# Quantising the weights of two feed-forward layers inside the expert loop of an earlier layer

## The chip, the cores and the metric

The kernel runs on one core of a Trainium2 chip. The metric is device time in microseconds (us). The program passes one activation (2 x 1024 tokens of 256 numbers, kept on chip as 16 tiles of 128 tokens) through eight layers, each a block of its own: all engines meet at its end.

## The reference

The eight layers are attention, mixture of experts, selective scan, feed-forward, test-time training, feed-forward, attention, mixture of experts, each with a norm ahead and a residual behind. The change touches the second, fourth and sixth. What they compute, cut to what matters:

```python
# layer 2, mixture0: 8 experts, 2 per token, and a shared expert
top_p, top_i = jax.lax.top_k(jax.nn.softmax(logits), 2)
top_p = top_p / top_p.sum(-1, keepdims=True)
out = shared(x) + sum_over_chosen(top_p * (silu(x @ ew1.T) * (x @ ew3.T)) @ ew2.T)

# layer 4, forward1: ternary weights with a scale per group of 64 neighbours
def _ternary_weight(w, group_size):
    wb = w.astype(jnp.bfloat16)
    wg = wb.reshape(-1, group_size)
    scale = jnp.clip(jnp.mean(jnp.abs(wg), axis=-1, keepdims=True), 1e-08, None)
    q = jnp.clip(jnp.round(wg / scale), -1.0, 1.0)
    return (q * scale).reshape(w.shape)
out = rms_norm(square(relu(x @ w1.T))) @ w2.T        # hidden 1024

# layer 6, forward2: ternary weights with one threshold per matrix
def absmean_quant(w):
    scale = jnp.mean(jnp.abs(w))
    return jnp.sign(w) * (jnp.abs(w) >= scale * 0.7)
out = gelu(x @ w1_q.T + b1) @ w2_q.T + b2            # hidden 1024
```

## The kernel before

**Engines and queues.** Each layer is a `Block` with one hand-written program for each engine: TensorE (`pe`), VectorE (`dve`), ScalarE (`act`), GpSimd (`pool`) and SyncE (`sp`, which issues most DMAs, all on one queue). An engine runs its program in order, and semaphores order the engines among each other. There is no scheduler: the order of the code is the order of the work.

**`mixture0`.** The tokens are sorted by expert into 39 blocks of 128 rows in DRAM (`m0_xe_rows`): GpSimd scatters the 16 token tiles twice (32 indirect DMAs), SP takes the blocks back one by one (`take(j)`, a ring of 8 tiles `xe`), and SP stores each block's answer (`store(j)`). The work runs in 55 units: the shared expert on tiles 0 to 10, then the 39 blocks (units 11 to 49), then the shared expert on tiles 11 to 15. In loop step u TensorE does `gate_up(u)`, `turn_x` of the next block (transposes of its rows, which wait for the load that `take` issued), `down(u-2)` and `turn_h(u-1)`; ScalarE does `silu(u)` and two copies out of PSUM; VectorE does `hidden(u)` (line 1061) and `result(u-2)` (line 1073 for a block). SP's list for block j is `take(j)`, then `store(j-4)`, which waits for that block's `result`: so `take(j+1)` is issued only behind that store. At the end GpSimd gathers the answers back (32 indirect DMAs into `back`, 16 tiles x 2), and VectorE adds them to `x` with their weights (`gathered`).

**`forward1` and `forward2`.** Both use `FeedForward`. The normed activation is turned (`norm_tensor`, `norm_scalar`) and split into three bf16 parts: ScalarE makes the first and second (`split_scalar`), GpSimd the differences (`split_pool`: 16 operations of 128x512, lines 1459 and 1454). The loop has 4 channels of 512 tokens and 8 units each: TensorE's `up` (6 matmuls a unit, 4 banks ahead), ScalarE's ReLU or GELU and two conversions, VectorE's `rest_of` and `third_part`, and the down products of the channel before (`downs_after`). ScalarE comes to the loop only when its part of the split is done. In `forward1` GpSimd also squares the hidden values (`f1_sq`).

Weights are quantised at the head of each layer, on VectorE, behind the norm. In `forward1` these are ten operations, most over all 4096 columns of a partition (lines 1679 to 1699); TensorE then turns the 32 blocks of the result (line 1617), and ScalarE copies them into `w1T` and `w2T` (line 1644). In `forward2` VectorE sums absolute values, TensorE adds them over the partitions with a matrix of ones, VectorE compares (lines 2519 to 2532), and then adds `b2` to the 16 tiles of `x` (line 2535).

Of the kernel before, what the change touches and what calls it, by code (L numbers as in the profile page):

```python
# [16 lines left out]
BF16 = mybir.dt.bfloat16  # L17
# [617 lines left out]
XE_RING = 8  # L635
YE_RING = 8


def mixture0(core):
# [3 lines left out]
    with ExitStack() as ctx:  # L643
# [47 lines left out]
        back = sb("m0_back", [P, NT, SELECT, D])  # L691
# [52 lines left out]
        with nc.Block() as block:  # L744
            @block.sync
            def _(sp):
# [14 lines left out]
                load(EXPERTS, 1, shared_in)  # L761
                sp.wait_ge(zeros_ready, 1)
# [40 lines left out]
            def _(pool):  # L803
# [4 lines left out]
                pool.memset(one_row[:, :], 1.0).then_inc(consts, 1)  # L808
                pool.memset(h[:, :, HID:HC * P], 0.0).then_inc(consts, 1)
# [21 lines left out]

                for k in range(YE_RING):
                    pool.wait_ge(ye_out[k], stored_to(k))
                for t in range(NT):
                    for k in range(SELECT):
                        pool.indirect_dma_start(
                            out=back[:, t, k, :], out_offset=None, in_=ye_rows[:, :],
                            in_offset=bass.IndirectOffsetOnAxis(row_i[:, k, t:t + 1], 0),
                            bounds_check=ROWS - 1, oob_is_err=False).then_inc(back_in[t], 16)

            @block.tensor
            def _(pe):
# [60 lines left out]
                def down(u):  # L903
# [5 lines left out]
                    for m, (m0, mw) in enumerate(HID_CHUNKS):  # L909
                        mm = pe.matmul(ps[:, DOWN_BANK + u % 2, 0:D], hT[0:mw, u % 2, m0:m0 + P],  # L910
                                       w2[0:mw, whose, m, :].rearrange("p a n -> p (a n)"), start=m == 0,
                                       stop=m == HC - 1)
                    mm.then_inc(down_done, 1)
# [46 lines left out]
            def _(dve):  # L960
# [103 lines left out]
                def result(u):  # L1064
                    kind, i = units[u]
                    dve.wait_ge(down_done, u + 1)
                    if kind == "shared":
# [7 lines left out]
                def gathered(t):  # L1075
                    dve.wait_ge(back_in[t], 16 * SELECT)
                    for k in range(SELECT):
                        if k:
                            dve.wait_ge(acc_ready, SELECT * t + k)
                        dve.scalar_tensor_tensor(x[:, t, :], back[:, t, k, :], pair_w[:, k, t:t + 1], x[:, t, :],  # L1080
                                                 ALU.mult, ALU.add).then_inc(acc_ready, 1)

                first_choice()
                for u in range(NU + 2):
                    if u < NU:
                        hidden(u)
                    if u == 0:
# [318 lines left out]
class FeedForward:  # L1406


    def __init__(self, core, ctx, layer, n):
        self.ps, self.x, self.xnT, self.n = core.ps, core.x, core.xnT, n  # L1410
        self.w1T = core.sb(ctx, layer + "_w1T", [P, DC, FF], BF16)
        self.w2T = core.sb(ctx, layer + "_w2T", [P, FC, D], BF16)
# [127 lines left out]
def forward1(core):  # L1540

    nc, ins, ps, x, xnT, ident = core.nc, core.ins, core.ps, core.x, core.xnT, core.ident
    GROUP = 64
    NG = 2 * D * FF // P // GROUP
    HALF = NG // 2
    RMS_EPS = float(np.finfo(np.float32).eps)
    with ExitStack() as ctx:
# [7 lines left out]
        w = sq[:, 0, :, :].rearrange("p m (k e) -> p (m k) e", e=GROUP)  # L1555
        wb = sb("f1_wb", [P, NG, GROUP], BF16)
        total = sb("f1_total", [P, NG])
        mean = sb("f1_mean", [P, NG], BF16)
        scale = sb("f1_scale", [P, NG], BF16)
        limit = sb("f1_limit", [P, 2, NG])  # L1560
        up1 = sb("f1_up1", [P, NG, GROUP], BF16)
        q = sb("f1_q", [P, NG, GROUP], BF16)
# [7 lines left out]
        w_in = core.sem("f1_w_in")  # L1570
        quant = core.sem("f1_quant")
        w_ready = core.sem("f1_w_ready")
# [13 lines left out]
        with nc.Block() as block:  # L1586
            @block.sync
            def _(sp):
                sp.dma_start(w[:, 0:HALF, :].rearrange("p (c g) e -> p c (g e)", c=FC),
                             by_chunk(ins["L1_ffn_W_fc"])).then_inc(w_in, 16)  # L1590
                sp.dma_start(w[:, HALF:NG, :].rearrange("p (c g) e -> p c (g e)", c=DC),
                             by_chunk(ins["L1_ffn_W_proj"])).then_inc(w_in, 16)
                sp.wait_ge(w_in, 32)

# [15 lines left out]
            def _(pe):  # L1610
                norm_tensor(pe, n)
                pe.wait_ge(w_ready, 1)
                for g in range(len(turns) // 4):
# [5 lines left out]
                    turn.then_inc(wturn_done, 1)  # L1619
                pe.wait_ge(f.weights_ready, len(turns) // 4)  # L1620
# [15 lines left out]
            def _(act):  # L1636
                norm_scalar(act, n)
                split_scalar(act, f)
                for g in range(len(turns) // 4):
# [4 lines left out]
                    act.activation(out, ps[:, g % 2, :], ACT.Copy).then_inc(f.weights_ready, 1)  # L1644

# [1812 lines left out]
```

## Time and profile before

| | |
|---|---|
| Median of 3 runs | 2376.75 us (2375.14 to 2376.85) |
| Profiled execution | 2376.08 us |
| Its span in the profile | 2374.4 us, mean granted TensorE clock 0.816 |
| Busy: TensorE matmuls | 1753.4 us (74%) |
| Busy: VectorE | 1451.3 us (61%) |
| Busy: ScalarE | 883.0 us (37%) |
| Busy: GpSimd | 688.8 us (29%) |

The times in rows are those of the profiled execution, in us from the start of its span; 1.7 us of its time lie around the span. The busy shares are means over eight layers with different limits, so a stage is read by itself. A row of a timeline gives the start, the length, engine, line, operation, output <- inputs, how often it runs back to back, and in brackets how long the engine idled ahead of it and what ended that. `mixture0` lies between 490 and 798, `forward1` between 1107 and 1287, `forward2` between 1844 and 1972.

### The profile page before, as it was taken

The numbers are of one execution on the slowest core, as the hardware profiler recorded it, in microseconds if no ns is written. First come the engines' busy times: TensorE is split into PE (matmuls) and PEld (weight loads), VectorE is DVE, ScalarE is ACT, GpSimd is POOL, SyncE is SP. The second block draws the span as 40 slices with busy tenths as digits, with TensorE's granted clock in tenths as the row PEclk, the third lists the DMA queues.
The fourth block names the chain that finished last, engine by engine and source line by source line (L and its number), as shares of the span: only waits on it lengthen the run. The fifth ranks groups of instructions, "written<-read, shape, count | busy, mean of one in ns | idle before, by whom it ended". The sixth has DMA issues, their size and how long they took to land. (4 is left out here: it accounts for less than half of the span.)

```text
span 2374.4 us, 40450 instructions
## 1 busy us (share of the span) xinstructions
PE 1753.4 (74%) x14921; PEld 1226.5 (52%) x14921; DVE 1451.3 (61%) x3650; ACT 883.0 (37%) x1998; POOL 688.8 (29%) x801
## 2 busy tenths in 40 slices
PE   4599999987998336664397878888875497856662
PEld 2344444565776125654165657777764264535442
DVE  4476677341223569999786268888887864462222
ACT  2145655421222143333442145555541471442220
POOL 4211111014002426664631012222210401036884
PEclk9789999978999669998698865555556797867997
DMA  3611020072422112221001710000000100066856
GB/s 104 153 15 35 22 55 2 1 244 93 134 63 70 43 47 77 75 71 54 0 2 31 132 20 2 2 2 2 2 2 0 38 1 25 8 198 156 179 95 157
DMA packets 113247, 143.10 MB, mean 60 GB/s; under 512 B 36663, under 2 KB 93532, under 8 KB 112924
## 3 DMA queue, kind: packets, MB, share of 16 engines
q1 hardware_dynamic: 95516, 111.13, 16.8%
q0 software_dynamic: 15360, 27.28, 5.7%
q8 instruction: 122, 2.00, 0.4%
q10 hardware_dynamic: 2176, 2.10, 0.3%
q14 instruction: 73, 0.60, 0.1%
HBM read 97.42 MB, written 43.02 MB: 59 GB/s over the span
## 5 line engine op out<-in xcount | busy, mean ns | idle before, releaser
L577 DVE TENSOR_REDUCE a_negmax<-ps 128x1 f32<-128x512 f32 (+3 forms) x384 | 207.5, 556 | 82.7 <-PE ps L408 37.7
L543 ACT ACTIVATE a_prob<-ps 128x1024 f32<-128x1024 f32 (+1 forms) x192 | 155.4, 811 | 109.5 <-PE ps L438 71.2
L1228 POOL TENSOR_TENSOR s_drive<-s_size,s_b_wide 128x1024 f32<-128x1024 f32 x64 | 150.7, 2356 | 138.2 <-DVE s_h L1383 70.8
L1985 POOL TENSOR_TENSOR t_k_tok<-t_packed,t_head_w 128x256 f32<-128x256 f32 x128 | 77.4, 626 | 385.2 <-PE ps L2071 339.5
L1283 PE MATMUL ps<-ident,s_part 128*128 128x128 f32 x1024 | 130.3, 281 | 64.8 <-DVE s_part L1391 64.8
L1283 PEld LDWEIGHTS ps<-ident,s_part 128*128 128x128 f32 x1024 | 124.3, 195 | 75.4 <-DVE s_part L1391 70.7
L1383 DVE TENSOR_TENSOR_SCAN s_h<-ps,s_drive 128x1024 f32<-128x1024 f32 x64 | 146.6, 2290 | 2.6 <-POOL s_drive L1228 2.6
L2187 ACT ACTIVATE t_k_wide<-t_kT,t_row_head 128x64 f32<-128x64 f32 x512 | 127.9, 331 | 28.7 <-DVE t_qT L2303 28.7
L97 PE MATMUL ps<-ident,xn 128*128 128x128 f32 x224 | 45.6, 368 | 120.5 <-DVE xn L84 118.8
L405 PE MATMUL ps<-a_k_stack,a_q_stack 96*128 96x512 bf16 (+3 forms) x384 | 131.1, 345 | 4.6 <-DVE a_negmax L577 2.8
L1332 ACT ACTIVATE ps<-s_dt,s_a_neg 128x1024 f32<-128x1024 f32 x64 | 71.6, 1118 | 165.8 <-DVE s_h L1383 156.8
L1061 DVE TENSOR_TENSOR m_h<-m_silu,ps 128x341 f32<-128x341 f32 x55 | 28.3, 514 | 141.9 <-ACT m_silu L943 141.9
L3303 DVE TENSOR_TENSOR m_hT<-m_silu,ps 96x128 f32<-96x128 f32 x64 | 18.1, 283 | 151.9 <-ACT m_silu L3230 151.9
L1511 PE MATMUL ps<-f_xpart,f_w1T 128*128 128x512 bf16 x384 | 93.2, 398 | 20.1 <-DVE f_w2T L2532 11.4
L3111 POOL DMA_INDIRECT acc_rows<-m_ye,m_row_i x64 | 100.7, 1574 | 23.8 <-issue 17.4
L1523 PE MATMUL ps<-f_w2T,f_hpart 128*128 128x256 bf16 x768 | 92.5, 281 | 20.3 <-DVE f_hpart L1494 20.3
L434 PE MATMUL ps<-a_q_stack,a_k_stack 99*128 99x512 bf16 (+3 forms) x384 | 104.0, 332 | 0.8 <-ACT a_q_stack L530 0.7
L97 PEld LDWEIGHTS ps<-ident,xn 128*128 128x128 f32 x224 | 34.8, 190 | 131.2 <-DVE xn L84 125.9
L451 PE MATMUL ps<-a_prob,a_v 128*17 128x256 f32 (+3 forms) x1536 | 100.0, 333 | 2.8 <-DVE a_o L586 2.3
L2071 PE MATMUL ps<-t_g,t_k_tok 128*64 128x8 f32 x1024 | 65.8, 255 | 48.4 <-DVE t_g L2385 48.4
L878 PE MATMUL ps<-m_w,m_xeT 128*128 x312 | 96.8, 452 | 0.0
L1523 PEld LDWEIGHTS ps<-f_w2T,f_hpart 128*128 128x128 bf16 x768 | 76.3, 101 | 36.2 <-DVE f_hpart L1494 22.7
(471 smaller groups left out, 4357.7 us busy)
## 6 DMA issues: line engine op xcount, KB each, us to landing
s_b_wide<-s_b_rows SPq DMA_DIRECT2D x32, 512.0 KB, 3.7
m_w_gu<-L_ffn_gate_up SPq DMA_DIRECT2D x64, 192.0 KB, 3.5
a_parts<-a_part SPq DMA_DIRECT2D x48, 128.0 KB, 2.0
a_q_stack<-a_parts SPq DMA_DIRECT2D x96, 64.0 KB, 2.8
a_k_stack<-a_parts SPq DMA_DIRECT2D x96, 64.0 KB, 2.9
m_w_d<-L_ffn_down SPq DMA_DIRECT2D x64, 96.0 KB, 3.8
m_w<-L_ffn_w13T SPq DMA_DIRECT2D x2, 2728.0 KB
m_xe_rows<-m_zeros SPq DMA_DIRECT2D x13, 384.0 KB, 6.1
```

Of the source, the lines that this page charges most:

```text
L405: mm = pe.matmul(ps[:, bank, 0:w], q_stack[0:SROWS, g % 2, j, b * S + qt * P:b * S + (qt + 1) * P], k_stack[0:SROWS, g % 2, j, b * S + h * ...
L434: mm = pe.matmul(ps[:, bank, q0:CH], k_stack[0:MROWS.stop, g % 2, j, b * S + kb * P:b * S + (kb + 1) * P], q_stack[0:MROWS.stop, g % 2, j, ...
L451: mm = pe.matmul(ps[32 * j:32 * j + VROW, O_BANK, at], v[:, b * TPB + kb, g * QUAD + j, :], prob[:, every % 2, j, at], start=kb + e == 0, ...
L543: act.activation(prob[:, s % 2, i % 2 * 2:i % 2 * 2 + 2, q0:CH], ps[:, bank:bank + 2, q0:CH], ACT.Exp).then_inc(exp_ready, 1)
L577: dve.tensor_reduce(negmax[:, g % 2, r, h, i:i + 1], ps[:, PIECE_BANK + every % 2, 0:w], AX.X, ALU.max, negate=True).then_inc(max_ready, 1)
L878: mm = pe.matmul(ps[:, GU_BANK + 2 * (u % 2) + v, 0:HID], tokens[c], w13[:, whose, c, v * HID:(v + 1) * HID].rearrange("p a n -> p (a n)") ...
L1228: pool.tensor_tensor(drive[:, s % 2, :], dtx[:, c, span(i)], b_wide[:, i % WIDE, :], ALU.mult).then_inc(drive_ready, 1)
L1283: mm = pe.matmul(y_at(t, s % DC), part[:, s % 2, t * P:(t + 1) * P], ident[:, :], start=False, stop=s % PER_B >= PER_B - DC, skip_group_ch ...
L1383: dve.tensor_tensor_scan(h[:, s % 2, :], wide(DECAY_BANK), drive[:, s % 2, :], 0.0, ALU.mult, ALU.add).then_inc(h_ready, 1)
L1523: mm = pe.matmul(f.ps[:, DOWN_BANK + d % 2, 0:D], f.hpart[:, b, ch % 2, m, t * P:(t + 1) * P], f.w2T[:, m, :], start=m == 0 and b == 0, st ...
L2187: act.activation(k_wide[:, m % 2, :, h, :].rearrange("p (b c) t -> p b c t", b=B), k_in, ACT.Copy, scale=con["row_head"][:, h:h + 1]).then ...
L3111: pool.indirect_dma_start(out=acc_rows[a][:, :], out_offset=bass.IndirectOffsetOnAxis(row_i[:, j:j + 1], 0), in_=ye[:, j % YR, :], in_offs ...
```

## The change

All quantising moves into VectorE's program of `mixture0`, between `hidden(u)` and `result(u-2)`, two steps in each loop step from u = 4 on. A new generator `quantised` yields after each step: 56 steps for `forward1` (eight pieces of 512 columns, seven steps each), 8 sums of absolute values, 8 empty steps around one small matmul of TensorE (unit 37) that adds the sums over the partitions, one for the thresholds, and 16 steps for `forward2`'s two matrices. The results stay on chip in two tiles that live from `mixture0` to the end of `forward2`. The raw weights pass through the memory of `back`, which shrinks from 16 tiles to a ring of 8; GpSimd's gather waits until quantising is over, and from tile 8 on for the tile eight earlier. SP loads two pieces ahead of the zeros, six pieces behind the stores of the expert loop (`PIECE_LOADS`), and the two 1 MB matrices of `forward2` behind the store of block 18 (`MATRIX_LOADS`).

`forward1` begins with the turning of the weights, ahead of the norm on TensorE and ScalarE. `forward2` loses its quantising, and the sums with `b2` move from VectorE to GpSimd, behind its splits.

```diff
+BACK_RING = 8
+PIECES, PIECE = 8, WEIGHTS // 8
+def piece_in(sp, qz, ins, i):
+    if i >= 2:
+        sp.wait_ge(qz.step, PIECE_STEPS * (i - 2) + 1)
...
+def matrices_in(sp, qz, ins):
+    sp.wait_ge(qz.step, PIECE_STEPS * (PIECES - 1) + 1)
+    for k, name in enumerate(("L2_ffn_w1T", "L2_ffn_w2T")):
+        sp.dma_start(qz.matrix(k).rearrange("p (c n) -> p c n", c=(DC, FC)[k]),
+                     by_chunk(ins[name])).then_inc(qz.matrix_in, 16)
+def quantised(dve, qz):
+    for i in range(PIECES):
...
+        dve.wait_ge(qz.piece_in[i % 2], 16 * (i // 2 + 1))
+        dve.tensor_copy(qz.wb[:, :, :], raw).then_inc(qz.step, 1)
+        yield
+        dve.tensor_reduce(qz.total[:, :], qz.wb[:, :, :], AX.X, ALU.add, apply_absolute_value=True).then_inc(qz.step, 1)
+        yield
...
+    dve.wait_ge(qz.matrix_in, 32)
+    for k in range(2):
+        for i in range(4):
+            dve.tensor_reduce(qz.part[:, k, i:i + 1], qz.matrix(k)[:, i * PIECE:(i + 1) * PIECE], AX.X, ALU.add,
+                              apply_absolute_value=True).then_inc(qz.step, 1)
+            yield
...
+QUANT_FROM, SIZES_UNIT = 4, 37
+PIECE_LOADS = {0: 2, 1: 3, 4: 4, 8: 5, 11: 6, 15: 7}
+MATRIX_LOADS = 22
 mixture0, sp:
                 load(EXPERTS, 1, shared_in)
+                for i in range(2):
+                    piece_in(sp, qz, ins, i)
...
                     if j >= 4:
                         store(j - 4)
+                    if j in PIECE_LOADS:
+                        piece_in(sp, qz, ins, PIECE_LOADS[j])
+                    if j == MATRIX_LOADS:
+                        matrices_in(sp, qz, ins)
 mixture0, pool:
+                pool.wait_ge(qz.step, ALL_STEPS)
                 for t in range(NT):
+                    if t >= BACK_RING:
+                        pool.wait_ge(acc_ready, SELECT * (t - BACK_RING + 1))
 mixture0, dve:
                 for u in range(NU + 2):
                     if u < NU:
                         hidden(u)
+                    if u >= QUANT_FROM:
+                        for _ in range(2):
+                            next(ahead, None)
 forward1, pe:
-                norm_tensor(pe, n)
-                pe.wait_ge(w_ready, 1)
                 for g in range(len(turns) // 4):
...
+                norm_tensor(pe, n)
 forward2, pool:
                 split_pool(pool, f)
+                pool.wait_ge(w_in, 32)
+                pool.wait_ge(n.xn_ready, NT)
+                for t in range(NT):
+                    pool.tensor_tensor(x[:, t, :], x[:, t, :], b2[:, :], ALU.add).then_inc(b2_in_x, 1)
```

On SP, in the middle of the expert loop, rows of blocks (`m_xe`) and answers (`m_ye`) alternated before:

```order
L776 DMA m_ye_rows<-m_ye 128x256
L772 DMA m_xe<-m_xe_rows 128x256
L776 DMA m_ye_rows<-m_ye 128x256
L772 DMA m_xe<-m_xe_rows 128x256
L776 DMA m_ye_rows<-m_ye 128x256
```

Now, around the store of block 18 (the tile name `m_back` is the memory that the raw matrices pass through):

```order
L910 DMA m_xe<-m_xe_rows 128x256
L914 DMA m_ye_rows<-m_ye 128x256
L698 DMA m_back<-L_ffn_w1T 128x2x1024
L698 DMA m_back<-L_ffn_w2T 128x8x256
L910 DMA m_xe<-m_xe_rows 128x256
L914 DMA m_ye_rows<-m_ye 128x256
```

The two matrices now stand between a store and the load of block 23's rows, on the same queue.

On VectorE, in units 31 and 32, `hidden` (`m_h`) and `result` (`m_ye`) alternated before:

```order
L1061 TENSOR_TENSOR m_h<-m_silu,ps 128x341
L1073 COPY m_ye<-ps 128x256
L1061 TENSOR_TENSOR m_h<-m_silu,ps 128x341
L1073 COPY m_ye<-ps 128x256
```

Now:

```order
L1211 TENSOR_TENSOR m_h<-m_silu,ps 128x341
L734 TENSOR_TENSOR f_ternary<-m_above,f_ternary 128x512
L737 TENSOR_TENSOR f_ternary<-f_ternary,m_scale 128x512
L1226 COPY m_ye<-ps 128x256
L1211 TENSOR_TENSOR m_h<-m_silu,ps 128x341
L743 TENSOR_REDUCE m_size_part<-m_back 128x1 x2
L1226 COPY m_ye<-ps 128x256
```

Two steps stand ahead of each `result`, and the first `m_size_part` waits for the matrices of `matrices_in`.

On ScalarE, at the head of `forward1`, the root of the variance (`f_std`) came first before, and the eight copies of turned weights behind all splits. Now:

```order
L1781 ACTIVATE f_w1T<-ps 128x512 x4
L1781 ACTIVATE f_w2T<-ps 128x512 x4
L105 ACT_TABLE_LOAD
L105 ACTIVATE f_std<-f_mv,eps 128x16
L110 ACTIVATE xnT<-ps 128x2x2x128 x8
L1600 ACTIVATE f_xpart<-xnT 128x2x256 x2
```

The copies and the table load stand ahead of the root.

## Rows read from the trace of the kernel before

**Rows 1.** Windows, all engines (us, busy (instructions) each, clock, DMA share, GB/s)

```profile
560.00:580.00 20.00, 5.93 (x16) 4.44 (x17) 0.42 (x1) 0.88 (x2) 7.95 (x9) 0.57 0.28 92
...
640.00:680.00 40.00, 40.00 (x184) 29.89 (x183) 8.93 (x20) 11.47 (x28) 0.00 (x0) 1.00 0.22 64
...
1120.00:1148.00 28.00, 1.40 (x10) 0.84 (x8) 27.76 (x10) 9.65 (x17) 25.15 (x11) 0.60 0.00 1
```

**Rows 2.** Timeline of VectorE, head of `forward1` (start, us, engine, line)

```profile
1119.35 2.29 DVE L1679 CAST f_wb<-f_sq 128x4096 bf16<-128x4096 f32 x1
...
1129.64 5.31 DVE L1692 TENSOR_TENSOR f_up<-f_wb,f_limit 128x4096 bf16<-128x4096 bf16 x1
```

**Rows 3.** Timeline of GpSimd, head of `forward1`

```profile
1122.85 2.26 POOL L1459 TENSOR_TENSOR xnT<-xnT,f_xpart 128x512 f32<-128x512 f32 x2 [15.63 <-ACT f_xpart L1441]
...
1129.52 1.15 POOL L1454 TENSOR_TENSOR f_xpart<-xnT,f_xpart 128x512 bf16<-128x512 f32 x1
...
1130.63 5.33 POOL L1459 TENSOR_TENSOR xnT<-xnT,f_xpart 128x512 f32<-128x512 f32 x1
```

**Rows 4.** Timeline of ScalarE, head of `forward1`

```profile
1113.55 0.31 ACT L105 ACTIVATE f_std<-f_mv,eps 128x16 f32<-128x16 f32 x1 [5.17 <-DVE f_mv L79]
...
1153.60 1.07 ACT L1644 ACTIVATE f_w1T<-ps 128x512 bf16<-128x512 f32 x2
...
1157.47 1.09 ACT L1644 ACTIVATE f_w2T<-ps 128x512 bf16<-128x512 f32 x2 [0.21 <-PE ps L1617]
...
1161.46 0.60 ACT L1658 ACTIVATE f_relu<-ps 128x512 f32<-128x512 f32 x1 [2.90 <-PE ps L1511]
```

**Rows 5.** Timeline of four engines, head of `forward2`

```profile
1860.07 2.26 POOL L1459 TENSOR_TENSOR xnT<-xnT,f_xpart 128x512 f32<-128x512 f32 x2 [15.56 <-ACT f_xpart L1441]
...
1872.86 15.03 DVE L2535 TENSOR_TENSOR x<-x,f_b 128x256 f32<-128x256 f32 x16
...
1877.80 1.33 POOL L1454 TENSOR_TENSOR f_xpart<-xnT,f_xpart 128x512 bf16<-128x512 f32 x1
...
1883.05 0.63 ACT L1446 ACTIVATE f_xpart<-xnT 128x512 bf16<-128x512 f32 x1 [1.95 <-POOL xnT L1459]
...
1883.69 1.28 ACT L2506 ACT_TABLE_LOAD   x1
...
1884.99 0.69 ACT L2506 ACTIVATE f_h<-ps,f_b 128x512 f32<-128x512 f32 x1
...
1889.07 0.67 ACT L2506 ACTIVATE f_h<-ps,f_b 128x512 f32<-128x512 f32 x1
...
1890.83 0.67 ACT L2506 ACTIVATE f_h<-ps,f_b 128x512 f32<-128x512 f32 x1
...
1902.32 2.79 PE L1523 MATMUL ps<-f_w2T,f_hpart 128*128 128x256 bf16 x24 [2.28 <-DVE f_hpart L1494]
```

**Rows 6.** Timeline of VectorE and TensorE, units 31 and 33

```profile
664.44 0.51 DVE L1061 TENSOR_TENSOR m_h<-m_silu,ps 128x341 f32<-128x341 f32 x1 [2.69 <-ACT m_silu L943]
...
672.04 0.38 PE L890 MATMUL ps<-ident,m_xe 128*128 128x128 f32 x2
```

**Rows 7.** Timeline of the SP queue, unit 31

```profile
666.28 0.43 SPq L772 DMA_DIRECT2D m_xe<-m_xe_rows  x1
```

**Rows 8.** DMA issues of `forward2` (count, KB each, us from issue to landing)

```profile
f_raw<-L_ffn_w2T SPq DMA_DIRECT2D x1, 1024.0 KB, 7.3
...
f_b<-L_ffn_b_cols SPq DMA_DIRECT2D x1, 4.0 KB, 7.1
```

**Rows 9.** Tile m_xe_rows: the scatter (count, ns min/median/max, first and last start)

```profile
L827 POOL DMA_INDIRECT m_xe_rows<-xn,m_row_i x32: 972/973/1197, 529.6 to 569.4; - x32
```

**Rows 10.** Timeline of TensorE, same work after idle times, `forward1`

```profile
1216.76 4.43 PE L1523 MATMUL ps<-f_w2T,f_hpart 128*128 128x256 bf16 x24 [2.23 <-DVE f_hpart L1494]
...
1246.18 2.79 PE L1523 MATMUL ps<-f_w2T,f_hpart 128*128 128x256 bf16 x24 [2.23 <-DVE f_hpart L1494]
```

**Rows 11.** Line 1985: a GpSimd sum of 128x256 (ns min/median/max)

```profile
L1985 POOL TENSOR_TENSOR t_k_tok<-t_packed,t_head_w x128: 622/625/680, 1333.9 to 1750.2; 128x256 f32<-128x256 f32 x128
```

More of the change, by code:

```diff
@@ L635, with __init__, raw, matrix @@
 XE_RING = 8
+BACK_RING = 8
 YE_RING = 8
+FF = 1024
+FC = FF // P
+GROUP = 64
+WEIGHTS = 2 * D * FF // P
+PIECES, PIECE = 8, WEIGHTS // 8
+PIECE_STEPS, ALL_STEPS = 10, 107
+SIZES_AT = PIECE_STEPS * PIECES + 2 * 4 + 1
+class Quantise:
+    def __init__(self, core, ctx, room):
+        self.core, self.ps, self.room = core, core.ps, room
+        groups = PIECE // GROUP
+        self.wb = core.sb(ctx, "m0_wb", [P, groups, GROUP], BF16)
+        self.above = core.sb(ctx, "m0_above", [P, groups, GROUP], BF16)
+        self.total = core.sb(ctx, "m0_total", [P, groups])
+        self.mean = core.sb(ctx, "m0_mean", [P, groups], BF16)
+        self.scale = core.sb(ctx, "m0_scale", [P, groups], BF16)
+        self.limit = core.sb(ctx, "m0_limit", [P, 2, groups])
+        self.ones = core.sb(ctx, "m0_ones_f", [P, P])
+        self.part = core.sb(ctx, "m0_size_part", [P, 2, 4])
+        self.size = core.sb(ctx, "m0_size", [P, 2])
+        self.mean2 = core.sb(ctx, "m0_mean2", [P, 2])
+        self.limit2 = core.sb(ctx, "m0_limit2", [P, 2, 2])
+        self.piece_in = [core.sem(f"m0_piece_in{k}") for k in range(2)]
+        self.matrix_in = core.sem("m0_matrix_in")
+        self.step = core.sem("m0_quant_step")
+        self.ones_ready = core.sem("m0_ones_f_ready")
+        self.mean2_ready = core.sem("m0_mean2_ready")
+    def raw(self, i):
+        return self.room[:, i % 2 * 1024:i % 2 * 1024 + PIECE]
+    def matrix(self, k):
+        return self.room[:, k * WEIGHTS // 2:(k + 1) * WEIGHTS // 2]
@@ new lines, in piece_in @@
+def piece_in(sp, qz, ins, i):
+    if i >= 2:
+        sp.wait_ge(qz.step, PIECE_STEPS * (i - 2) + 1)
+    if i < PIECES // 2:
+        src = by_chunk(ins["L1_ffn_W_fc"])[:, 2 * i:2 * i + 2, :]
+        sp.dma_start(qz.raw(i).rearrange("p (c n) -> p c n", c=2), src).then_inc(qz.piece_in[i % 2], 16)
+    else:
+        j = i - PIECES // 2
+        src = by_chunk(ins["L1_ffn_W_proj"])[:, j // 2, j % 2 * PIECE:(j % 2 + 1) * PIECE]
+        sp.dma_start(qz.raw(i), src).then_inc(qz.piece_in[i % 2], 16)
@@ L912, in down @@
                                        stop=m == HC - 1)
+                    if u == SIZES_UNIT:
+                        pe.wait_ge(qz.ones_ready, 1)
+                        pe.wait_ge(qz.step, SIZES_AT)
+                        mm = pe.matmul(ps[:, DOWN_BANK + u % 2, SIZE_COLS], qz.ones[:, :], qz.size[:, :], start=True, stop=True)
                     mm.then_inc(down_done, 1)
@@ L1079, in gathered @@
                             dve.wait_ge(acc_ready, SELECT * t + k)
-                        dve.scalar_tensor_tensor(x[:, t, :], back[:, t, k, :], pair_w[:, k, t:t + 1], x[:, t, :],
+                        dve.scalar_tensor_tensor(x[:, t, :], back[:, t % BACK_RING, k, :], pair_w[:, k, t:t + 1], x[:, t, :],
                                                  ALU.mult, ALU.add).then_inc(acc_ready, 1)
                 first_choice()
+                ahead = quantised(dve, qz)
                 for u in range(NU + 2):
@@ L1410, in __init__ @@
         self.ps, self.x, self.xnT, self.n = core.ps, core.x, core.xnT, n
-        self.w1T = core.sb(ctx, layer + "_w1T", [P, DC, FF], BF16)
-        self.w2T = core.sb(ctx, layer + "_w2T", [P, FC, D], BF16)
+        if layer == "f2":
+            self.w1T = core.ternary2[:, 0, :].rearrange("p (c n) -> p c n", c=DC)
+            self.w2T = core.ternary2[:, 1, :].rearrange("p (c n) -> p c n", c=FC)
+        else:
+            self.w1T = core.sb(ctx, layer + "_w1T", [P, DC, FF], BF16)
+            self.w2T = core.sb(ctx, layer + "_w2T", [P, FC, D], BF16)
         self.xpart = core.sb(ctx, layer + "_xpart", [P, BITS, DC, TOK], BF16)
@@ L3368, in _ @@
                 pool.wait_ge(consts_ready, 4)
+        ahead = ExitStack()
         for layer in LAYER_FUNCTIONS:
+            if layer is mixture0:
+                core.ternary = core.sb(ahead, "f_ternary", [P, WEIGHTS // GROUP, GROUP], BF16)
+                core.ternary2 = core.sb(ahead, "f_ternary2", [P, 2, WEIGHTS // 2], BF16)
             with nc.cleanup_on_exit():
                 layer(core)
+            if layer is forward2:
+                ahead.close()
 def laid_out(inputs):
```

152 lines of the change are left out of this document (63 added, 89 removed).

## Prediction

> **What bounds the kernel now.** The program runs eight layers one after the other, so the change is priced layer by layer, and I read the windows first, to see which engine is full in the three layers that the change touches. In `mixture0`'s expert loop TensorE is busy for 40.00 of 40.00 us at clock 1.00, with 184 matmuls, at 19 a unit 9.7 units, or one every 4.13 us; VectorE has 8.93 us of work there and GpSimd none [rows 1]. That loop is bound by TensorE, and VectorE has 4.13 - 0.92 = 3.2 us free in each unit. At the head of `forward1` it is the other way round: of 28 us VectorE fills 27.76 and GpSimd 25.15, TensorE 1.40 [rows 1].
>
> The timeline of that head shows why. VectorE quantises (from 1119.35), one operation of 4096 columns taking 5.31 us; beside it GpSimd subtracts bf16 parts from the activations (`split_pool`), alone one operation every 1.11 us, but 5.33 us for the operation that meets VectorE's 5.31 [rows 2, 3]. So the two engines take turns, each waiting out the other's whole operation. ScalarE follows GpSimd's list, then copies the turned weights (1153.60 to 1158.56, 4.96 us), and its first ReLU, the true start of the layer's loop, is at 1161.46 [rows 4]. `forward2` has the same shape: GpSimd's first split is at 1860.07, the last conversion on ScalarE at 1883.05, a table load of 1.28, the first GELU at 1884.99, and the first down product at 1902.32 after waiting for VectorE [rows 5].
>
> **Head of `forward1`.** With quantising gone, VectorE is idle while GpSimd splits. ScalarE now does the eight copies first: the stage opens at 1113.55 - 5.17 - 1.28 = 1107.1, the first four turned blocks take about 0.6 (estimate, from a copy's 1.07 for two), then 4.96, then the table load of 1.28: 1113.9, so the root of the variance, which stood at 1113.55, is 0.4 late [rows 4, 5]. GpSimd then starts at 1122.85 + 0.4 = 1123.25. ScalarE's last conversion needs the 14th of its 16 operations: 14 x 1.11 = 15.5, so 1138.8 [rows 3]. A conversion takes 0.63 [rows 5], and at 1139.4 the first ReLU finds four finished products. That is 22.0 us before 1161.46. GpSimd's last two splits now fall into the loop and hold VectorE up a little: I take 21.7. Bounds: 20.5, if ScalarE's head is one copy round (1.2) later than I think, and 22.5.
>
> **Head of `forward2`.** The same 14 operations end at 1860.07 + 15.5 = 1875.6; conversion 0.63, table load 1.28, first GELU at 1877.5 instead of 1884.99: 7.5 us. Then the first channel of eight units, one per 1.76 us (1889.07 to 1890.83), bound by ScalarE [rows 5]. It took 17.3 us before, to 1902.32, as VectorE came late from its sums with `b2` (15.03 us, to 1887.9). Those 16 sums are now GpSimd's, after its splits, beside VectorE's `rest_of` and `third_part`. Undisturbed the channel would take 8 x 1.76 + 0.8 = 14.9 us. Taking turns it is longer: a VectorE operation of 4096 columns and one GpSimd split make 5.31 us, one of 256 columns and a split 1.33 [rows 2, 3, 5], so 512 columns hold the port (5.31 - 1.33) / 3840 x 512 = 0.53 us; a GpSimd sum of 256 columns takes 0.62 [rows 11], of which I take 0.55. Two VectorE operations a unit, each behind one sum, make 2 x 1.08 = 2.16, 0.40 over 1.76; 16 sums last eight units, 3.2, less 0.6 that VectorE has in hand: 17.5 us. Gain 7.5 + 17.3 - 17.5 = 7.3. Bounds: 9.9 if the sums cost nothing, and 4.1 if each pair costs 1.24.
>
> **What the expert loop pays: VectorE.** From 1.04 ns a column a compare or multiply of 512 columns takes 0.53, the cast 2.29 / 8 = 0.29 [rows 2]; two steps a unit come to 1.1 to 1.5 us (the threshold pair of the second layer, estimated at up to 0.9 for its longer half) against 3.2 free. They stand between a unit's `hidden` and the `result` of two units before; `hidden` of the next unit keeps its place, since VectorE idled 2.69 us ahead of it [rows 6], and `result` is up to 0.9 later, where TensorE needs it two units on. Cost nothing; if this cover is gone, see the last rival. The one extra product (two columns) goes in this nothing.
>
> **The big load.** SP issues two loads of 1 MB behind the store of block 18, in unit 31 (VectorE's `hidden` at 664.44, the 32nd of its line), and ahead of the load of block 23's rows. That load was issued at 666.28 and TensorE turned those rows at 672.04 [rows 6, 7], so it has 5.8 us and used some 2.3. In `forward2` the same two loads land 7.3 us after the second's issue, and 4 KB queued right behind them land 7.1 us after their own issue [rows 8]: the queue serves in order. After the change the store comes 0.4 later and two issues of 0.45 stand ahead: issued at 667.6, behind 2 MB 674.7, with its own 128 KB 675.1. TensorE, which has no slack, waits 3.1 us. VectorE itself waits for the matrices in unit 32, so the next store and the next load of rows are late too: 0.3. Then the clock: the same 24 matmuls took 4.43 once and 2.79 once after idling 2.23 us [rows 10]; I take 1.0 of the possible 1.64. Sum 4.4, bounds 0 (rows not held up) and 6.0. The six smaller loads (256 KB, a quarter of one matrix, so under 2 us) fit into the 5.8 us.
>
> **The scatter.** In units 4 to 10 two pieces are quantised while GpSimd issues 32 scatter DMAs, one per 1.28 us from 529.6 to 569.4, at 973 ns median [rows 9]; TensorE idles behind them, with 5.93 us of work in 20 [rows 1]. Anything that slows GpSimd there is on the path. Before, VectorE's routing work on tensors beside it left the minimum and median alike (972, 973), so compares should cost nothing; casts beside a scatter are not shown. Bounds: 0, and all 14 steps, 2 x (0.29 + 4 x 0.53 + 0.3 + 4 x 0.2) = 7.0. I take 0.5, near the row. The Trainium skill (SBUF — State Buffer, Who interferes with whom) says that a cast or scalar operation of VectorE in a two-port mode locks GpSimd out of writing descriptors, and a tensor_tensor does not. No run here shows a cast in that place; by it the two casts and eight small operations, 2.2 us, would make the sum 2354.0, inside the likeliest case's own range.
>
> **The ring.** Back-gather t waits from tile 8 on for the tile eight earlier; VectorE uses each tile while the next is fetched, so nothing, and 0.3 for the extra waits on GpSimd (0 to 0.6).
>
> **Sum.** Profiled execution 2376.1 (span 2374.4 and 1.7 around it; 0.7 under the median of 2376.75): 2376.1 - 21.7 - 7.3 + 4.4 + 0.5 + 0.3 = 2352.3.
>
> **Rivals.**
> - *The big load delays nobody* (0.15): rows of block 23 pass it, or TensorE loses less than VectorE's wait hides. For it: 5.8 us of lead. Against: the 4 KB of rows 8. Time 2348.
> - *GpSimd's sums with `b2` are free* (0.12). For it: GpSimd has the rest of the layer for them. Against: the 1.33 and 15.03 of rows 5, the same meeting with sides changed. Time 2349.7.
> - *The scatter is held up by all 14 steps* (0.10). For it: TensorE idles right behind it. Against: 972 and 973. Time 2358.8.
> - *The change frees nothing in the heads* (0.03): the 5.33 of a split is its own and not VectorE's. Then ReLU starts when the splits end, at 1153.1 + 0.6 + 0.4, 7.4 early, `forward2` gains nothing, the loop pays 5.2: 2373.9. Against: 1.11 in the same list.
> - *Slower* (0.03): VectorE becomes the bound of the expert loop. It takes more than 3.2 us of steps a unit to begin; over 38 units the gain of 29.0 less 5.2 is gone at 0.63 above that, 3.8 us a unit, two and a half times my dearest pair. At three times, 4.5, it is 38 x 1.3 = 49 in place of nothing: 2401.
>
> **Numbers.** Likeliest, as summed, 0.57, with its own range 2349 to 2356. Within 0.2% (4.8 us, about what a measurement of this kernel can tell from no change) falls only the fourth rival: 0.03; slower 0.03; faster 0.94. The range for 8 in 10 takes in the two rivals below and the scatter above: 2346 to 2360.
>
> **What would show it.** Splits of 1.11 to 1.15 us throughout both heads; first ReLU 22 us and first GELU 7.5 us after a shorter head; split or b2 sums of about 1.1 us a pair with VectorE's operations; one gap of about 3 us on TensorE in unit 33, ending with the load of rows, and a lower clock behind it; scatter still 1.28 us a piece. The prediction is wrong if TensorE shows gaps in other units, if the scatter's median rises, or if the first channel of `forward2` is nearer 15 or 21 us than 17.5.

## The result, and the profile after

The changed kernel takes 2362.7 us in the median of five runs (2358.0 to 2366.36); the kernel before 2375.14 us, also in five (2371.3 to 2376.85). The ratio is 0.9948, with a 95% interval of 0.9935 to 0.9961: faster, by more than the 0.2% that can be told from no change, but by about half of what was predicted (12.4 us of 23.8), and outside the range of 2346 to 2360. The profiled execution took 2366.36 us (span 2364.6) against 2376.08 (span 2374.4).

To see where the rest went I cut both spans into layers. Each layer begins with VectorE's statistics (`BATCH_NORM_STATS2`, 16 in a row), so the length of a layer is the distance from the first start of such a group to the next:

| layer | before, us | after, us | difference | predicted |
|---|---|---|---|---|
| attention0 | 480.91 | 481.01 | +0.10 | 0 |
| mixture0 | 308.46 | 315.50 | +7.04 | +5.2 |
| scan1 | 308.28 | 308.25 | -0.03 | 0 |
| forward1 | 180.78 | 159.56 | -21.22 | -21.7 |
| ttt2 | 556.44 | 556.94 | +0.50 | 0 |
| forward2 | 128.61 | 131.07 | +2.46 | -7.3 |
| attention3 | 101.29 | 103.93 | +2.64 | 0 |
| mixture3 | 300.15 | 298.82 | -1.33 | 0 |

Of the 14.0 us that are missing 9.8 lie in `forward2`, 1.8 in `mixture0`, 2.6 in a layer that the change doesn't touch.

**`forward1` did what it should.** Timeline of ScalarE and GpSimd in the changed kernel, head of `forward1` (start, us, engine, line, operation, idle time before it); the layer starts at 1114.28 instead of 1107.13:

```profile
1118.57 1.11 ACT L1781 ACTIVATE f_w2T<-ps 128x512 bf16<-128x512 f32 x2 [0.19 <-PE ps L1755]
...
1120.99 0.31 ACT L105 ACTIVATE f_std<-f_mv,eps 128x16 f32<-128x16 f32 x1
...
1130.08 2.26 POOL L1618 TENSOR_TENSOR xnT<-xnT,f_xpart 128x512 f32<-128x512 f32 x2 [15.70 <-ACT f_xpart L1600]
1132.30 1.15 POOL L1613 TENSOR_TENSOR f_xpart<-xnT,f_xpart 128x512 bf16<-128x512 f32 x1
...
1146.25 1.06 ACT L1797 ACTIVATE f_relu<-ps 128x512 f32<-128x512 f32 x2
```

The copies now stand ahead of the root; the root is 6.71 us behind the start of the layer (6.42 before), no split takes more than 1.16 us (5.33 in [rows 3]), and the first ReLU comes 31.97 us behind the start instead of 54.33 [rows 4], so 22.4 us early.

**`forward2` lost its gain behind the first GELU.** Timeline of four engines in the changed kernel, head of `forward2` (the layer starts at 1830.78):

```profile
1862.06 2.26 POOL L1613 TENSOR_TENSOR f_xpart<-xnT,f_xpart 128x512 bf16<-128x512 f32 x2
...
1864.08 0.69 ACT L2603 ACTIVATE f_h<-ps,f_b 128x512 f32<-128x512 f32 x1
1864.27 10.94 POOL L2587 TENSOR_TENSOR x<-x,f_b 128x256 f32<-128x256 f32 x16
...
1865.46 10.90 DVE L1645 TENSOR_TENSOR f_rest<-f_h,f_hpart 128x512 f32<-128x512 f32 x2 [22.37 <-ACT f_hpart L1629]
...
1875.79 0.63 ACT L1636 ACTIVATE f_hpart<-f_rest 128x512 bf16<-128x512 f32 x1 [9.13 <-DVE f_rest L1645]
...
1877.06 6.80 PE L1670 MATMUL ps<-f_xpart,f_ternary 128*128 128x512 bf16 x23 [7.04 <-ACT f_h L2603]
...
1889.58 4.46 PE L1682 MATMUL ps<-f_ternary,f_hpart 128*128 128x256 bf16 x24 [2.27 <-DVE f_hpart L1653]
```

The first GELU is 33.30 us behind the start, 40.64 before [rows 5]: 7.3 us early, as predicted. Then GpSimd's 16 sums run one on the other's heels, 10.94 / 16 = 0.684 us apart, and in that time VectorE finishes nothing. The first of its two `rest_of` is given by that line's own view as the longest of four (ns, min/median/max):

```profile
L1645 DVE TENSOR_TENSOR f_rest<-f_h,f_hpart x4: 677/692/10302, 1865.5 to 1879.4; 128x512 f32<-128x512 f32 x4
```

One `rest_of` of 10.30 us, the others 0.68. ScalarE waits 9.13 us for it, TensorE 7.04 for ScalarE, and the first down product starts 25.50 us behind the first GELU instead of 17.33. It then takes 4.46 us where it took 2.79 [rows 5]: the granted clock from 1889.6 to 1893.8 is 0.59, and TensorE had idled 7.04 and 2.27 us ahead. That does not follow every time: behind the same 25.51 us the product took 2.79 in one run below (the one with the old order in `forward1`). So -7.34 + (25.50 - 17.33) + (4.46 - 2.79) = +2.5.

**`mixture0`.** Timeline of SP, TensorE and VectorE in the changed kernel around the big load:

```profile
667.71 0.49 SPq L698 DMA_DIRECT2D m_back<-L_ffn_w2T  x1
668.25 0.58 SPq L910 DMA_DIRECT2D m_xe<-m_xe_rows  x1
...
668.39 0.38 PE L1036 MATMUL ps<-ident,m_xe 128*128 128x128 f32 x2
...
675.77 1.28 DVE L743 TENSOR_REDUCE m_size_part<-m_back 128x1 f32<-128x512 f32 x2 [6.18 <-DMA m_back<-L_ffn_w2T]
...
676.13 0.69 PE L1036 MATMUL ps<-ident,m_xe 128*128 128x128 f32 x2 [3.43 <-DMA m_xe<-m_xe_rows]
...
683.16 0.38 PE L1036 MATMUL ps<-ident,m_xe 128*128 128x128 f32 x2
```

Turned blocks stand 4.14 us apart elsewhere, but for the loop's first step (6.49 here, 6.80 before) and unit 37 (4.32). Here two steps take 7.74 and 7.03: 3.6 us of waiting for block 23's rows, then 2.9 us because a whole unit runs at the lower clock. The windows show it (us; busy time and instructions of PE, PEld, DVE, ACT, POOL; clock; DMA share; GB/s), against 1.00 throughout in [rows 1]:

```profile
676.00:678.00 2.00, 1.87 (x6) 1.61 (x7) 2.00 (x5) 0.38 (x1) 0.00 (x0) 0.50 0.00 0
...
682.00:684.00 2.00, 2.00 (x10) 1.50 (x9) 0.15 (x1) 0.64 (x2) 0.00 (x0) 1.00 0.03 9
```

0.50 is the level of 1.2 GHz, 1.00 that of 2.4.

### The profile page after: what moved, and what is told of

The parts are those of the page before. It is cut to its first block and busy times, and to the rows that moved or that the text cites. A ratio compares the mean times of both kernels' runs of the same rounds, so it can differ in the third digit from the quotient of the medians.

```text
span 2364.6 us, 40532 instructions
## 1 busy us (share of the span) xinstructions
PE 1749.6 (74%) x14904; PEld 1223.4 (52%) x14921; DVE 1443.0 (61%) x3723; ACT 882.6 (37%) x1998; POOL 678.4 (29%) x817
## 5 line engine op out<-in xcount | busy, mean ns | idle before, releaser
L405 PE MATMUL ps<-a_k_stack,a_q_stack 96*128 96x512 bf16 (+3 forms) x384 | 131.1, 345 | 4.6 <-DVE a_negmax L577 2.8
L2185 PEld LDWEIGHTS ps<-t_g,t_k_tok 128*64 128x64 f32 x1024 | 61.7, 221 | 58.3 <-issue 58.3
L354 POOL CAST a_m_part<-a_negmax 128x4 bf16<-128x4 f32 x64 | 12.3, 193 | 271.5 <-DVE a_negmax L581 187.6
L3249 PE MATMUL ps<-ident,m_xe 128*128 128x128 f32 x128 | 29.1, 312 | 81.7 <-DMA m_xe<-xg_rows,m_row_i 81.7
```

Of the source, the lines that this page charges most:

```text
L405: mm = pe.matmul(ps[:, bank, 0:w], q_stack[0:SROWS, g % 2, j, b * S + qt * P:b * S + (qt + 1) * P], k_stack[0:SROWS, g % 2, j, b * S + h * ...
L2185: mm = pe.matmul(ps[k * HALF:(k + 1) * HALF, W_BANK, a * TD:(a + 1) * TD], k_tok[:, p, a, k * HALF:(k + 1) * HALF], g[:, p, a * TG + k, :] ...
```

## The experiments

Stage lengths are taken as above; "loop" is the time from the first to the last turned block of the expert loop (160.1 us before, 166.6 in the changed kernel). All edits are made to the changed kernel.

**What holds VectorE up in `forward2`?** First a wait in front of each sum, so that each waits for its predecessor:

```diff
 for t in range(NT):
+    if t >= 1:
+        pool.wait_ge(b2_in_x, t)
     pool.tensor_tensor(x[:, t, :], x[:, t, :], b2[:, :], ALU.add).then_inc(b2_in_x, 1)
```

> The sums with b2 stay on GpSimd, but each waits for the one before it. Theory A (a run of GpSimd operations with no wait between them keeps VectorE's two-tensor operation out until the run ends): each wait is a gap in which VectorE gets in, so the first rest_of falls from 10.30 us to at most 1.4, sums and VectorE's operations alternate at about 1.1 us a pair, the stage forward2 falls from 131.07 us to about 121, and the kernel from 2362.7 to about 2353. Theory B (GpSimd goes first whenever it has something to do, waits or not): first rest_of again about 10 us or more, forward2 at 131 or, since each sum is now longer, a little above, time 2362.7 to 2365. Theory C (forward2 lost its gain to TensorE's lower clock): sums and rest_of change, forward2 stays within 1 us of 131.

Measured: 2359.04 us, ratio to before 0.9918 (0.9896 to 0.9939), `forward2` 124.91 us. VectorE and GpSimd in that kernel:

```profile
1861.27 17.40 POOL L2589 TENSOR_TENSOR x<-x,f_b 128x256 f32<-128x256 f32 x16
...
1862.45 0.89 DVE L1645 TENSOR_TENSOR f_rest<-f_h,f_hpart 128x512 f32<-128x512 f32 x1 [22.39 <-ACT f_hpart L1629]
...
1864.40 1.21 DVE L1653 TENSOR_TENSOR f_hpart<-f_rest,f_hpart 128x512 bf16<-128x512 f32 x1
1865.53 1.21 DVE L1645 TENSOR_TENSOR f_rest<-f_h,f_hpart 128x512 f32<-128x512 f32 x1
```

The first `rest_of` falls from 10.30 to 0.89, and then the operations stand 1.13 us apart: the turns that the prediction had counted on, at nearly its price of 1.08. Theory B is out, and C too, since `forward2` fell by 6.2 us. My 121 us was too low: a unit of two pairs takes 2.27 us instead of 1.76, and the sums last for about seven units, so the first down product comes 19.42 us behind the first GELU; and it took 4.37 us, not 2.79.

Is it the wait instruction, or a real pause? The same place with a wait that was satisfied long before:

```diff
+    pool.wait_ge(w_in, 32)
     pool.tensor_tensor(x[:, t, :], x[:, t, :], b2[:, :], ALU.add).then_inc(b2_in_x, 1)
```

> As the changed kernel, but each sum with b2 is preceded by a wait on a semaphore that was satisfied long before (the load of b2). Theory A with any wait instruction as the gap: first rest_of at most 1.4 us, forward2 about 121 us, time about 2353. Theory A with only a real pause as the gap: the sums stay 0.68 us apart, first rest_of about 10 us, forward2 about 131, time about 2362.7. Theory B: the latter too.

Measured: 2363.76 us (one run), `forward2` 131.07 us, to the hundredth that of the changed kernel.

```profile
1862.22 10.93 POOL L2588 TENSOR_TENSOR x<-x,f_b 128x256 f32<-128x256 f32 x16
...
1863.40 10.90 DVE L1645 TENSOR_TENSOR f_rest<-f_h,f_hpart 128x512 f32<-128x512 f32 x2 [22.38 <-ACT f_hpart L1629]
```

A wait that is already satisfied changes nothing; a real pause of GpSimd lets VectorE in. How often must it pause? One wait for the predecessor, at the ninth sum alone (`if t == NT // 2`):

> As the changed kernel, but the ninth of the sixteen sums with b2 waits for the eighth; no other pause. Theory A (VectorE gets in only at a pause, once per pause): the first rest_of waits for the first eight sums, about 8 x 0.684 - 1.2 + 0.6 = 4.9 us instead of 10.30, and the next operation of VectorE is held for the other eight, about 5.5 us; forward2 stays within 1.5 us of 131. Theory A2 (a run locks VectorE out only at its start, once it is in, the two take turns): the first as above, but the second run shows pairs of 1.1 us, forward2 about 126.

Measured: 2361.03 us (one run), `forward2` 124.90 us.

```profile
L1645 DVE TENSOR_TENSOR f_rest<-f_h,f_hpart x2: 1207/3038/4870, 1863.5 to 1868.2; 128x512 f32<-128x512 f32 x2
```

The first `rest_of` waits for the first run (4.87 us; 4.9 expected), and from then on the two take turns without any further pause: A2. Last, no pause at all, but a start behind VectorE's second `rest_of`:

```diff
+pool.wait_ge(f.rest_ready, 2)
 for t in range(NT):
     pool.tensor_tensor(x[:, t, :], x[:, t, :], b2[:, :], ALU.add).then_inc(b2_in_x, 1)
```

> As the changed kernel, but GpSimd's sixteen sums with b2 begin only when VectorE has done its second rest_of and goes on with third_part; no pause between the sums. Theory A2 (a run of GpSimd locks out only a VectorE that comes to it from idle; if VectorE is in its own run of operations, the two take turns): no operation of VectorE over 1.3 us, pairs of 1.13 us, forward2 at 121 to 125 us. Theory A3 (a run shuts VectorE out wherever VectorE pauses once, as it does for ScalarE in every unit, until GpSimd pauses itself): one operation of VectorE of 8 to 10.5 us behind its first wait, forward2 at 129 us or more.

> The kernel whose sums with b2 begin behind VectorE's second rest_of once more, since in the first execution TensorE ran at a granted clock of 0.542 over the whole span, so that its time tells nothing. Theory A2 (VectorE in a run of its own takes turns with the sums from the first on, as its rows showed): forward2 at 121 to 125 us, as with a pause in front of each sum (124.91). Theory A3: 129 us or more.

The first execution ran at a granted clock of 0.542 from end to end (2873.39 us), so only the second has a time: 2357.43 us (one run), `forward2` 125.17 us. VectorE's rows are alike in both; in the second:

```profile
1865.73 0.68 DVE L1653 TENSOR_TENSOR f_hpart<-f_rest,f_hpart 128x512 bf16<-128x512 f32 x1
1866.88 0.69 DVE L1645 TENSOR_TENSOR f_rest<-f_h,f_hpart 128x512 f32<-128x512 f32 x1 [0.46 <-ACT f_hpart L1629]
1867.48 1.21 DVE L1653 TENSOR_TENSOR f_hpart<-f_rest,f_hpart 128x512 bf16<-128x512 f32 x1
```

No operation over 1.22 us, in turns from the first sum on, though VectorE paused once for ScalarE (0.46). A3 is out for a pause of that kind; it fell within the first sum, which had itself had to wait for VectorE (1.01 us instead of 0.73), and a longer absence in the middle of the run is not tested. What the locked runs of sums have in common is that no sum had yet had to wait.

That is not the whole condition, and the kernel before shows it. There GpSimd's splits follow each other from 1122.85 on without a pause, 1.11 us apart, none of them held, when VectorE's operations come:

```profile
1126.18 1.15 POOL L1459 TENSOR_TENSOR xnT<-xnT,f_xpart 128x512 f32<-128x512 f32 x1
```

```profile
1126.36 1.01 DVE L1685 TENSOR_SCALAR f_scale<-f_mean 128x64 bf16<-128x64 bf16 x1
```

`f_scale` waits out one split (to 1127.33) and is done 0.04 us behind it. The compare of 1129.64 waits out the split of 1129.52, and then the next split waits for the compare [rows 2, 3]. Sums and splits differ in several things: the sums are shorter, they are all ready at once (the conversion that a split waits for ended only 0.4 to 2.1 us ahead of it), and VectorE came to the sums from 22 us of idling, to the splits straight from another operation. Which of these counts, no run separates.

Two ways to avoid the meeting. GpSimd with one sum a unit (`pool.wait_ge(f.h3_ready, t + 1)` ahead of each):

> The sums with b2 stay on GpSimd, one a unit, each behind VectorE's third_part of that unit. Theory A (only a run without pauses locks VectorE out): each sum delays at most one operation of VectorE by at most 0.68 us, units stay at 1.76 to 2.0 us, the first down product 16.3 to 18 us behind the first GELU, forward2 120 to 122 us, time about 2353. Theory B (GpSimd's sums cost VectorE their length wherever they stand): forward2 at 126 or more.

Measured: 2353.88 us (one run), `forward2` 120.60 us; VectorE's operations are 0.68 to 1.22 us long, and the unit still takes 1.76. And VectorE itself, one sum behind each `third_part`:

```diff
-                for t in range(NT):
-                    pool.tensor_tensor(x[:, t, :], x[:, t, :], b2[:, :], ALU.add).then_inc(b2_in_x, 1)
...
                     if s >= 1:
                         third_part(dve, f, s - 1)
+                    if 1 <= s <= NT:
+                        t = s - 1
...
+                        dve.tensor_tensor(x[:, t, :], x[:, t, :], b2[:, :], ALU.add).then_inc(b2_in_x, 1)
```

> GpSimd does no sums with b2; VectorE does one in each of the units 1 to 16, behind third_part. Theories A and B (the loss is GpSimd's sums, whatever the rule): VectorE has 1.76 us a unit and uses 1.4, a sum of 256 columns is estimated at 0.4, so units stay at about 1.8 us; the first down product starts 14.9 to 16 us behind the first GELU instead of 25.5; forward2 falls from 131.07 to between 119 and 122 us, the kernel from 2362.7 to between 2351 and 2354. Theory C (TensorE's clock): forward2 stays within 2 us of 131.

Measured: 2354.61 us, ratio 0.9897 (0.9880 to 0.9915), `forward2` 120.15 us. VectorE and TensorE:

```profile
1866.92 0.68 DVE L1653 TENSOR_TENSOR f_hpart<-f_rest,f_hpart 128x512 bf16<-128x512 f32 x1
1867.52 0.42 DVE L2624 TENSOR_TENSOR x<-x,f_b 128x256 f32<-128x256 f32 x1
1868.06 0.69 DVE L1645 TENSOR_TENSOR f_rest<-f_h,f_hpart 128x512 f32<-128x512 f32 x1
...
1879.95 2.79 PE L1682 MATMUL ps<-f_ternary,f_hpart 128*128 128x256 bf16 x24 [2.27 <-DVE f_hpart L1653]
```

A sum is 0.42 us and fits into each unit; the first down product comes 16.26 us behind the first GELU (1863.69) and takes 2.79 again. With the sums out of the way `forward2` is 10.9 us shorter than in the changed kernel: they, and the lower clock behind them, were the whole loss.

**What does the big load cost?** TensorE waited for rows and VectorE for the matrices in the same microseconds, so either could have been the cause. VectorE's wait moved three units on:

```diff
+    for _ in range(6):
+        yield
     dve.wait_ge(qz.matrix_in, 32)
...
-QUANT_FROM, SIZES_UNIT = 4, 37
+QUANT_FROM, SIZES_UNIT = 4, 39
```

(two of the empty steps behind the sums are left out).

> Loads as in the changed kernel, but VectorE comes to the sums of the two matrices six steps (three units, 12.4 us) later, so that it no longer waits for them. Theory D (TensorE's gap of 3.43 us in the expert loop is the rows of block 23 behind 2 MB in the queue): the gap stays at 3 to 3.6 us, the units around it lose 6 to 6.5 us, mixture0 stays at 315 to 316 us. Theory E (it is VectorE, which waits 6.18 us for the matrices with hidden and result queued behind): the gap goes, mixture0 falls to about 309.

Measured: 2367.05 us (one run), loop 166.7 us, `mixture0` 315.64.

```profile
674.20 0.69 PE L1038 MATMUL ps<-ident,m_xe 128*128 128x128 f32 x2 [3.16 <-DMA m_xe<-m_xe_rows]
```

The gap stays without VectorE's wait: it is the rows behind 2 MB in SP's queue. Then the two matrices in eight loads of a quarter each (matrix, quarter; VectorE as in the last kernel):

```diff
...
-MATRIX_LOADS = 22
+MATRIX_LOADS = {9: (1, 0), 12: (1, 1), 16: (1, 2), 18: (1, 3),
+                22: (0, 0), 23: (0, 1), 24: (0, 2), 25: (0, 3)}
```

> The two matrices come in eight loads of 256 KB behind eight stores (the four of the second matrix from block 9 on, those of the first from block 22 on) instead of two loads of 1 MB in one place, and VectorE reads them three units later; forward2 is that of the changed kernel. Theory D (rows of block 23 queue behind 2 MB): no gap over 0.5 us on TensorE behind block 10, so mixture0 loses 3.3 us, and 2.9 more where the lower clock followed the gap (315.5 us in the changed kernel's profile, 310.5 to 312.9 in others of the same expert loop): 309 to 310 us, the kernel near 2358. Theory F (the loop has no room for 2 MB of loads wherever they stand): several gaps of about 0.4 us each, mixture0 still 312 us or more.

Measured: 2359.81 us, ratio 0.9923 (0.9907 to 0.9940), `mixture0` 309.50, loop 160.7 us. The turned blocks' line in this kernel (ns min/median/max, first and last start):

```profile
L1041 PE MATMUL ps<-ident,m_xe x78: 271/272/447, 573.5 to 734.3; 128*128 128x128 f32 x78
```

No block waits longer than 0.2 us (two steps are 4.34 and 4.35), and the loop has its old length but 0.6 us. Theory D; F is out.

**Both repairs**, and two loads of pieces moved ahead of the loop's first load of rows:

> Both repairs: VectorE does the sums with b2, one a unit, and the two matrices come in eight loads of 256 KB; besides, two loads of pieces stand ahead of the expert loop's first load of rows instead of behind it. If the two losses are what the traces say and add up: forward2 120 us, mixture0 309 us, the kernel 2354.6 less 3.3 to 5.4, 2349 to 2352. If they don't add (the time lost in one place was waited for in another anyway): 2354 or more.

Measured: 2348.53 us (2347.59 to 2349.49), ratio 0.9874 (0.9858 to 0.9891); `forward2` 120.12, `mixture0` 309.58. The gains add up: 1.0 - 0.9874 is 1.26%, against 0.52% for the changed kernel, 0.51% more for the sums and 0.25% more for the loads. In the median it is the fastest of all.

**The scatter.** With both repairs, quantising begins in unit 11 (`QUANT_FROM = 11`, three steps a unit, the loads moved accordingly):

> As the kernel with both repairs, but VectorE begins to quantise in unit 11, behind the scatter, with three steps a unit instead of two. If two compares in the scatter cost 0.5 us there: every piece of the scatter at 0.97 us again, none at 1.29 or 1.17, and 0.5 us less from the start of the scatter to the first turned block. If three steps a unit fit into VectorE's 3.2 us (3 x 0.69 + 0.92 = 2.99): units at 4.14 us and the time 0.5 us below the kernel with both repairs, which a measurement can't tell; if they don't, units longer than 4.14 us and the kernel slower by 1 us or more.

Measured: 2351.41 us (2346.28 to 2353.14), ratio 0.9880 (0.9863 to 0.9896), no faster than both repairs; `mixture0` is 312.37 us instead of 309.58. The scatter is clean (its longest DMA is its first, 1.20 us, as in [rows 9]), and from its start to the first turned block it is 44.55 us, against 45.07 with both repairs and 44.52 before. But the pieces now crowd into the first blocks beside `blank_sums`, which moves 512 KB a unit, and TensorE waits for rows three times, 2.7 us in all:

```profile
620.91 0.44 PE L1041 MATMUL ps<-ident,m_xe 128*128 128x128 f32 x2 [1.85 <-DMA m_xe<-m_xe_rows]
```

I had looked at VectorE's three steps alone; they fit, the queue did not.

**What was the order in `forward1` worth?** Norm and splits first again, turning and copying of the weights behind them, on TensorE and ScalarE:

> As the changed kernel, but in forward1 TensorE and ScalarE turn and copy the weights behind the norm and the splits, as before the change. If the copies were hidden in the splits' shadow by the new order: f_std 0.3 us earlier, the first ReLU later by the copies (4.96 us) and the wait for its first product (2.9), so forward1 goes from 159.56 to about 167 us and the time to about 2369; of the 21.2 us that forward1 gained, 7.6 were the order's and 13.6 that VectorE no longer quantises beside the splits. If the order is worth nothing: forward1 within 1 us of 159.5.

Measured: 2368.94 us (one run), `forward1` 166.35 us.

```profile
1145.48 1.09 ACT L1783 ACTIVATE f_w2T<-ps 128x512 bf16<-128x512 f32 x2 [0.21 <-PE ps L1756]
1149.46 0.60 ACT L1797 ACTIVATE f_relu<-ps 128x512 f32<-128x512 f32 x1 [2.90 <-PE ps L1670]
```

So of the 21.2 us, 6.8 come from the new order and 14.4 from VectorE's leaving the splits alone.

## Why the prediction was wrong

- **Head of `forward1`, -21.7:** right, -21.22. The splits were slow by VectorE's doing and are at 1.15 us now, the copies hide behind the statistics. The ReLU was even 22.4 us early; 1.1 us were given back in the loop, not 0.3.
- **Head of `forward2`, the first GELU 7.5 earlier:** right, 7.3.
- **Head of `forward2`, the first channel 17.5 us:** wrong, and this is the step that failed: "Taking turns it is longer: [...] Two VectorE operations a unit, each behind one sum, make 2 x 1.08 = 2.16". It took 25.50. In [rows 2, 3, 5] two engines took turns, and I carried that over to GpSimd's sums. There VectorE, when it comes into the run from idling, doesn't get every second turn but none, until the run ends or pauses: 10.30 us in a run of 16 sums, 4.87 us in one of 8, 0.89 us with a pause before each. Where the turns did come, the pair cost 1.13. The sum that was off is 25.5 - 17.5 = 8.0 and the slow first down products behind it, 1.7: together 9.7 of the 9.8 us that `forward2` missed. The lock-out is 6.1 of the 8.0. The other 1.9 would have been missed with turns as well, which gave 19.42 us: the undisturbed channel is not 14.9 but 16.26 (with one sum a unit on VectorE), so "sums are free" would have been 1.4 us dearer too, and the 0.6 that VectorE was to have in hand did not show (19.42 - 16.26 = 3.2, not 2.6). Why splits gave turns and sums did not stays open. (The bound of 4.1 for a pair of 1.24 leaves that 0.6 out; with it, it comes to 4.7.)
- **The Trainium skill** says of this meeting (SBUF — State Buffer, Who interferes with whom) that whoever issues first gets the shared ports for the whole instruction and the other fully blocks. For one instruction that agrees with the 1.13 us a pair; by it alone a `rest_of` would wait for one sum of 0.73 us. Measured was a wait for the fourteen or so that were left of the sixteen (10.30 us), so here the measurement decides: what held VectorE up is the run.
- **The big load, +4.4:** mechanism right, size in two parts. The wait for rows was 3.6 (3.1 predicted), and the next load cost nothing (0.3 predicted). The clock was priced at 1.0 and is 2.9 or 0.1: of nine profiles with the two 1 MB loads, four lost 6.25 to 6.48 us in these two units, five 3.32 to 3.62. The profiled execution was one of the four. The six smaller loads held nobody up in it, as predicted; in seven of the nine profiles one step among the first blocks is 0.2 to 0.6 us longer.
- **VectorE's steps cost nothing:** right for the steps. The one extra product, which I had put with them, costs 0.17 us (unit 37 takes 4.32 instead of 4.14).
- **The scatter, +0.5:** the size is right, 0.52 (last section), but by luck: it comes from two compares, which the prediction had at nothing. **The ring, +0.3:** 0; from the last turned block to the end of `mixture0` it is 64.66 us before and 64.68 after.
- **Not in the sum:** `attention3` is 2.6 us longer, in code that is the same. Its windows 20 to 40 us behind its start show the clock, before and after:

```profile
1992.96:2012.96 20.00, 13.86 (x78) 7.38 (x79) 7.78 (x13) 3.83 (x7) 10.94 (x16) 0.66 0.00 1
```

```profile
1981.85:2001.85 20.00, 13.94 (x96) 9.26 (x95) 5.77 (x10) 4.45 (x8) 7.97 (x12) 0.50 0.00 0
```

Over the experiments this layer took 101.35 to 105.45 us. In the second run with the late start, whose layer is the changed kernel's, it took 101.35, as before (101.29, one profile); so the change does not force the longer layer. Whether it makes it more frequent, and what decides the clock there, stays open.

## What to carry to other kernels

Turns seen in one place of a trace say that two engines meet, not who yields in another: a run of splits under way let VectorE in after one operation, a run of sums did not, so the price of a new meeting is an open term until it is measured. Work moved to GpSimd beside a VectorE that others wait for is best given out one operation a unit, each behind a signal that comes anyway (120.6 us instead of 131.1 here), or kept on VectorE if it has the room. A load that goes ahead of rows which the bound engine needs is cut to what the lead can hide: eight loads of 256 KB, spread over the loop, were hidden where two of 1 MB cost 3.3 to 6.5 us, and the same pieces beside other large transfers cost 2.7 again.

## What the runs showed of the hardware that was not expected

- GpSimd's sums in an undisturbed run are 0.73 us long and start 0.684 apart, so each begins before its predecessor's record ends. That leaves no moment between them in which VectorE could get in, but it does not explain the lock-out: the splits of [rows 3] overlap in the same way (1.15 us long, 1.11 apart), and VectorE got in between them.
- A gap of TensorE of nearly the same length was followed by the lower clock in some executions and not in others: gaps of 3.43 and 3.16 us by a unit of 7.0 to 7.1 us, gaps of 3.08, 3.15 and 3.34 by one of 4.23. The length alone doesn't tell them apart.
- A compare of VectorE holds a scatter DMA of GpSimd that starts within it. In the changed kernel (the median is 0.97):

```profile
541.22 0.69 DVE L728 TENSOR_TENSOR m_above<-m_wb,m_limit 128x512 bf16<-128x512 bf16 x1
...
556.76 0.68 DVE L731 TENSOR_TENSOR f_ternary<-m_wb,m_limit 128x512 bf16<-128x512 bf16 x1
```

```profile
541.47 1.29 POOL L970 DMA_INDIRECT m_xe_rows<-xn,m_row_i  x1 [0.30 <-issue]
...
557.12 1.17 POOL L970 DMA_INDIRECT m_xe_rows<-xn,m_row_i  x1 [0.30 <-issue]
```

The two are 0.32 and 0.20 us longer, and only they (the scatter's first DMA takes 1.20 in both kernels); each is longer by 0.12 less than what was left of the compare when the DMA started (0.44 and 0.32). With quantising behind the scatter both delays are gone. By the Trainium skill (SBUF — State Buffer, Who interferes with whom) a `tensor_tensor`, such as these compares, takes only the shared read port and, as an inference there, leaves descriptor writing alone, while casts can lock it; here the compares did cost, and the measurement decides. Of the two casts (0.42 us, at 536.54 and 549.10) only the second had a DMA start within it, 0.08 us before its end, and that one took 0.97: what a cast costs there is still not shown.
